# A two-graph network on eight cores: inputs laid out by partition, and fewer transfers ahead of the first products

## The chip, the cores and the metric

The kernel runs on the 8 cores of one Trainium2 chip, each core on its own two of the 16 graphs; no core waits for another. The metric is the time of one execution on the device, in microseconds, of the slowest core.

## The reference, cut to what matters

Per graph there are 512 nodes with 384 features (x) and a 512 x 512 adjacency matrix of zeros and ones. All in float32:

```
h = relu(layernorm(x));  x = x + L0(h, adj)      # two layers, softmax attention
h = relu(layernorm(x));  x = x + L1(h, adj)      # two layers, explicit exp attention
L0 layer: a = softmax(h h^T / sqrt(384)) * adj, rows divided by their sums
          ctx = upper(a) (h Wl^T + bl) + diag(a) (h Ws^T + bs) + lower(a) (h Wr^T + br)
          h = relu(layernorm(ctx) * g + beta)
L1 layer: u = h (h W_left^T)^T above and on the diagonal, h (h W_right^T)^T below, / sqrt(384)
          a = exp(u) * adj, rows divided by their sums;  ctx = a (h W_lin^T + b_lin)
          h = relu(layernorm(ctx) * a + b)
```

## The kernel before, in words

One core holds both of its graphs in SBUF all the time: x, the adjacency and its transpose, each as four row tiles of 128 nodes (tile t is rows 128 t to 128 t + 127, one row per partition). Every product is done in three parts (high by high, high by low, low by high), so each operand is split: ScalarE rounds it to a high part, VectorE or GpSimd subtracts to get the low part.

The order of all work is a written list, ORDER, of stages (name, graph, layer), which each engine walks through for itself; semaphores hold the engines together. The first stages are X 0 and X 1 (statistics of the input x), T (transposes of the normalised h), E (scores), F (values and exponentials), H and K (context). The change touches only the beginning.

The beginning, for graph 0. VectorE waits for x tile t, takes its statistics (line 894), copies and aggregates them (lines 899 and 901), adds epsilon (line 904); GpSimd takes the inverse root (line 1315); for tiles 0 and 1 VectorE makes the offset (line 909) and ScalarE normalises (line 767); for tiles 2 and 3 VectorE normalises by itself (line 920). The statistics of all four tiles come first on VectorE, in the order 0, 1, 2, 3. TensorE transposes each normalised tile (line 558), ScalarE rounds it with the relu (line 771), VectorE makes the low part (line 926). Then TensorE computes the scores, high parts first: row 0 needs tile 2, and row 1 needs tile 3, the last one (line 507), then the low parts (lines 518 and 519), then the first values with the first weight matrix (line 478). Until the first tile is there, TensorE runs 13 products of zeros (line 461) to be kept at work.

ScalarE rounds weight matrix 0 after its four roundings of h and matrix 1 in the score stage (line 705), GpSimd splits them (line 1305). Statistics of graph 1's x follow on VectorE after graph 0's low parts.

Loads: ScalarE issues x tiles 1 and 3 of graph 0. SP issues tiles 0 and 2, waits until tile 1 is in, and issues weight matrices 0 and 1 (line 391), the four tiles of graph 1's x (line 400), the transposed adjacency of graph 0 (line 440), matrix 2, three biases, and the rest. Each transfer of x has a semaphore of its own. In memory x, adjacency and weights are row after row; a tile's 128 rows go to 128 partitions, and of a larger input each partition takes rows that are 128 apart.

Of the kernel before, what the change touches and what calls it, by code (L numbers as in the profile page):

```python
# [26 lines left out]
P = 128  # L27
# [13 lines left out]
W_SLOTS, RAW_SLOTS = 4, 3  # L41
# [50 lines left out]


def program(nc, x, adj, adj_t, wl, bl, ws, bs, wr, br, ln_w, ln_b, w_left, w_right, w_lin, b_lin, ln_a, ln_b2, norm_t, out):
    B, S, D = x.shape
    NT, NC = S // P, D // P
    DX = D + 2
    SCALE = float(D) ** -0.5
    AFTER = 1
# [1 line left out]
    TILES = range(NT)  # L101
# [76 lines left out]
    with ExitStack() as ctx:  # L178
        def sb(name, shape, dt=F32):
            return ctx.enter_context(nc.sbuf_tensor(name, shape, dt))  # L180

        def signal(name, k, step=1):
            return Signal(ctx, nc, name, k, step)
# [4 lines left out]
        xs = [sb(f"x{b}", [P, NT, D]) for b in range(B)]  # L188
        adjs = [sb(f"adj{b}", [P, NT, S]) for b in range(B)]
        adjt = [sb(f"adjT{b}", [P, NT, S]) for b in range(B)]  # L190
# [25 lines left out]
        wraw = sb("wraw", [P, RAW_SLOTS, NC, D])  # L216
# [23 lines left out]
        xvec = {k: sb("x" + k, [P, B, 2, NT]) for k in ("va", "root", "off")}  # L240


        x_in = [[ctx.enter_context(nc.semaphore(f"x_in{b}_{t}")) for t in TILES] for b in range(B)]
        adj_in = [ctx.enter_context(nc.semaphore(f"adj_in{b}")) for b in range(B)]
        adjt_in = [ctx.enter_context(nc.semaphore(f"adjT_in{b}")) for b in range(B)]
        w_raw = [signal(f"w_raw{r}", [k for k in range(len(MATRICES)) if k % RAW_SLOTS == r], 16) for r in range(RAW_SLOTS)]
# [130 lines left out]
        def by_rows(a):  # L377
            return a.rearrange("(t p) s -> p t s", p=P)
# [4 lines left out]
        @block.sync  # L383
        def _(sp):
            def load_raw(k):
                l, s = MATRICES[k]
                if k >= RAW_SLOTS:

                    sp.wait_ge(w_split.sem, w_split.at(k - RAW_SLOTS))
                w = ((wl, wr, ws) if l in SOFT else (w_left, w_right, w_lin))[s][l % 2]  # L390
                sp.dma_start(wraw[:, k % RAW_SLOTS], w.rearrange("(c p) o -> p c o", p=P)).then_inc(w_raw[k % RAW_SLOTS].sem, 16)

            def load_bias(s, l):
                b = ((bl, br, bs) if l in SOFT else (None, None, b_lin))[s][l % 2:l % 2 + 1, :]
                sp.dma_start(bias[:, s, :], b.partition_broadcast(P)).then_inc(bias_in[s].sem, 16)

            def load_x(b, tiles):
                rows = by_rows(x[b])
                for t in tiles:
                    sp.dma_start(xs[b][:, t, :], rows[:, t, :]).then_inc(x_in[b][t], 16)  # L400

            def run(s, b, l):
                if s == "F" and b == 0 and l in (0, 2):
                    if l == 2:

                        sp.wait_ge(affine_done.sem, affine_done.at((1, 1, NT - 1)))
                    g_, b_ = (ln_w, ln_b) if l == 0 else (ln_a, ln_b2)
                    sp.dma_start(gb[:, 0, :], g_[1:2, :].partition_broadcast(P)).then_inc(gb_in.sem, 16)
                    sp.dma_start(gb[:, 1, :], b_[1:2, :].partition_broadcast(P)).then_inc(gb_in.sem, 16)
                for k in SPLIT_IN.get((s, b, l), ()):  # L410
                    if k + RAW_SLOTS < len(MATRICES):
                        load_raw(k + RAW_SLOTS)
                if s == "K" and b == 1 and l < LAYERS - 1:

                    used = right_bias_done if l in SOFT else ctx_done
                    sp.wait_ge(used.sem, used.at((1, l, NT - 1)))
                    for w in range(3):
                        if w == 2 or l + 1 in SOFT:
                            load_bias(w, l + 1)
                if (s, b, l) in RESIDUAL_IN and RESIDUAL_IN[(s, b, l)][1] == LAYERS - 1:  # L420
                    store(RESIDUAL_IN[(s, b, l)][0])

            def store(b):
                rows = by_rows(out[b])

                order = [0, 3, 1] if (b, LAYERS - 1) == LAST else TILES
                for t in order:
                    if t in DIRECT and (b, LAYERS - 1) == LAST:
                        sp.wait_ge(direct_resid_done.sem, direct_resid_done.at((b, LAYERS - 1, t)))
                    else:  # L430
                        sp.wait_ge(resid_done.sem, resid_done.at((b, LAYERS - 1, t)))
                    sp.dma_start(rows[:, t, :], xs[b][:, t, :]).then_inc(stored, 16)

            load_x(0, (0, 2))

            sp.wait_ge(x_in[0][1], 16)
            load_raw(0)
            load_raw(1)
            load_x(1, TILES)
            sp.dma_start(adjt[0][:, :, :], by_rows(adj_t[0])).then_inc(adjt_in[0], 16)  # L440
            load_raw(2)
            for s in (2, 0, 1):
                load_bias(s, 0)
            sp.dma_start(adjt[1][:, :, :], by_rows(adj_t[1])).then_inc(adjt_in[1], 16)
            sp.dma_start(gbt[:, :, :, :], norm_t).then_inc(gbt_in, 16)
            for b in range(B):
                sp.dma_start(adjs[b][:, :, :], by_rows(adj[b])).then_inc(adj_in[b], 16)
            for s in ORDER:
                run(*s)
            store(1)  # L450

            sp.wait_ge(stored, B * NT * 16)
# [3 lines left out]
        def _(pe):  # L456
# [25 lines left out]
            def split_product_late(dst, terms, lo_ready):  # L482

                for i, (shi, slo, rhi, _) in enumerate(terms):
                    pe.matmul(dst, shi, rhi, start=(i == 0), stop=False)  # L485
                    pe.matmul(dst, slo, rhi, start=False, stop=False)  # L486
                lo_ready()
                for i, (shi, _, _, rlo) in enumerate(terms):
                    ins = pe.matmul(dst, shi, rlo, start=False, stop=(i == len(terms) - 1))  # L489
                return ins  # L490
# [40 lines left out]
            def rows_times_w(job, t, s):  # L531
                _, b, l, _ = job
                dst = open_bank(job)
                cols, w = slice(t * P, (t + 1) * P), slot(l, s)
                split_product(dst[:, 0:D], [(hthi[b][:, c, cols], htlo[b][:, c, cols], whi[:, w, c, :], wlo[:, w, c, :])
                                            for c in range(NC)]).then_inc(full[job[0]].sem, 1)
# [160 lines left out]
        def _(act):  # L697
# [165 lines left out]
                    if k not in (1, 2):  # L863
                        round_w(k)

            rows = by_rows(x[0])
            for t in (1, 3):
                act.dma_start(xs[0][:, t, :], rows[:, t, :]).then_inc(x_in[0][t], 16)
            for s in ORDER:
                run(*s)  # L870

# [2 lines left out]
        def _(dve):  # L874
# [13 lines left out]

            def stats_x(b, ph, t):
                if ph == 0:  # L890
                    dve.wait_ge(x_in[b][t], 16)
                else:
                    dve.wait_ge(resid_done.sem, resid_done.at((b, 1, t)))
                dve.bn_stats(xstats[:, t, :], xs[b][:, t, :]).then_inc(xstats_done.sem, 1)
# [215 lines left out]
            def run(s, b, l):  # L1110
# [3 lines left out]
                if (s, b) == ("X", 0):  # L1114
                    for t in TILES:
                        stats_x(0, 0, t)
                        aggregate_x(0, 0, [t])
                        if 1 <= t <= 2:
                            offset_x(0, 0, [t - 1], t - 1)
                    for t in TILES[2:]:  # L1120
                        first_normalised(t)
                    for t in TILES:
                        first_lo(t)
                if (s, b) == ("X", 1):
                    for t in TILES:
                        stats_x(1, 0, t)
                    aggregate_x(1, 0, TILES)
                    offset_x(1, 0, TILES)

                    dve.wait_ge(full["T"].sem, full["T"].at((*FIRST, NT - 1)))  # L1130
                    normalise_input(1, TILES)
# [155 lines left out]
            for side in range(2):  # L1287
                rows = slice(side * NT, (side + 1) * NT)
# [176 lines left out]
_TRANSPOSED = ("L0_gnn_Wl", "L0_gnn_Ws", "L0_gnn_Wr", "L1_gnn_W_lin")  # L1465
# [32 lines left out]
```

## Time and profile before

| What | us |
|---|---|
| Median of 3 runs | 325.1 (324.84 to 325.44) |
| The profiled execution | 325.01 |
| Its span on the slowest core | 323.2 |
| Spans of the eight cores | 322.5, 323.2, 322.7, 323.0, 322.9, 323.2, 322.3, 322.6 |
| TensorE busy in the span | 312.6 (97%) |
| VectorE, ScalarE, GpSimd busy | 229.7, 145.0, 144.3 |

The span goes from the first to the last instruction of a core; the device time also holds what lies around it. Positions in time below are microseconds from a core's start of span. Matmuls are pipelined, so "busy" says that TensorE had work, not that it worked at its peak.

### The profile page before, as it was taken

How to read it: one execution, taken by the hardware profiler on the slowest of the kernel's cores; microseconds unless marked ns; L12 is line 12 of the kernel's file. 1: busy time of each engine (PE TensorE's matmuls, PEld its weight loads, DVE VectorE, ACT ScalarE, POOL GpSimd, SP SyncE). 2: the span in 40 equal slices, each digit the busy share in tenths (PEclk: the TensorE clock that was granted, in tenths of full speed). 3: DMA queues.
4: the chain of work that ended last, by engine and by line, in shares of the span. 5: the costliest groups of instructions: out<-in, count | busy, mean ns of one | idle time of the engine just before them, and what ended most of it. 6: DMA issues, size and time to landing. Idle time of an engine off the chain costs nothing.

```text
span 323.2 us, 4975 instructions; the slowest of 8 cores (322.3 to 323.2 us)
## 1 busy us (share of the span) xinstructions
PE 312.6 (97%) x1812; PEld 298.9 (92%) x1812; DVE 229.7 (71%) x613; ACT 145.0 (45%) x268; POOL 144.3 (45%) x161
## 2 busy tenths in 40 slices
PE   7999999999999999999999999999999999999990
PEld 5899999999998999999989999899998999889990
DVE  5799793885869986999978865445464464568676
ACT  2665306537186724738052480523925246152520
POOL 3562111108400362937524562605893077173745
PEclk9999999999999999999999999999999999999998
DMA  6999720000640011002313000000000000002002
GB/s 189 310 244 301 237 73 0 2 0 3 153 66 2 0 22 56 0 2 63 77 35 43 8 0 0 2 0 0 2 17 9 2 0 2 0 1 99 0 0 97
DMA packets 11111, 17.09 MB, mean 53 GB/s; under 512 B 848, under 2 KB 9040, under 8 KB 11088
## 3 DMA queue, kind: packets, MB, share of 16 engines
q1 hardware_dynamic: 10656, 16.20, 18.6%
q10 hardware_dynamic: 432, 0.59, 0.6%
q8 instruction: 14, 0.23, 0.3%
q14 instruction: 9, 0.07, 0.1%
HBM read 15.21 MB, written 1.57 MB: 52 GB/s over the span
## 4 chain that ended last, share of the span: by engine, by line
PE 92%; DVE 3%; DMA 2%; POOL 1%; ACT 1%; issue 0%; DVEq 0%; SPq 0%; POOLq 0%
PE bank L478 78%; PE bank L580 2%; PE bank L519 2%; PE bank L518 2%; PE bank L507 2%; DMA x<-in_x 2%; PE bank L545 1%; PE bank L649 1%; DVE bank L950 1%; PE bank L676 0%; PE bank L678 0%; PE bank L677 0%; PE bank L489 0%; PE bank L485 0%; PE bank L486 0%
## 5 line engine op out<-in xcount | busy, mean ns | idle before, releaser
L478 PE MATMUL bank<-whi,hThi 128*128 128x384 f32 x192 | 65.1, 339 | 0.3 <-DVE vlo L878 0.3
L478 PE MATMUL bank<-whi,hTlo 128*128 128x384 f32 x192 | 64.5, 336 | 0.0
L478 PE MATMUL bank<-wlo,hThi 128*128 128x384 f32 x192 | 64.5, 336 | 0.0
L1305 POOL TENSOR_TENSOR wlo<-wraw,whi 128x1152 fp32r<-128x1152 f32 x12 | 32.0, 2678 | 20.7 <-ACT whi L705 20.7
L478 PEld LDWEIGHTS bank<-whi,hThi 128*128 128x128 f32 x192 | 36.1, 188 | 1.2 <-DVE vlo L878 1.0
L790 ACT ACTIVATE vhi<-bank 128x512 fp32r<-128x512 f32 x24 | 14.2, 595 | 51.0 <-PE bank L478 51.0
L478 PEld LDWEIGHTS bank<-wlo,hThi 128*128 128x128 f32 x192 | 36.1, 188 | 0.2
L478 PEld LDWEIGHTS bank<-whi,hTlo 128*128 128x128 f32 x192 | 36.1, 188 | 0.0
L1423 POOL TENSOR_TENSOR e<-e,lower 128x128 f32<-128x128 f32 x16 | 11.4, 714 | 42.7 <-DVE e L1208 28.5
L478 PE MATMUL bank<-hThi,wlo 128*128 128x512 f32 x72 | 28.4, 394 | 0.0
L478 PE MATMUL bank<-hThi,whi 128*128 128x512 f32 x72 | 28.4, 394 | 0.0
L478 PE MATMUL bank<-hTlo,whi 128*128 128x512 f32 x72 | 28.4, 394 | 0.0
L478 PE MATMUL bank<-vhi,attThi 128*128 128x386 f32 x80 | 27.5, 344 | 0.0
L1140 DVE TENSOR_TENSOR vlo<-bank,vhi 128x512 fp32r<-128x512 f32 x24 | 16.4, 686 | 15.4 <-ACT vhi L790 15.4
L478 PE MATMUL bank<-vlo,attThi 128*128 128x386 f32 x80 | 27.0, 338 | 0.0
L478 PE MATMUL bank<-vhi,attTlo 128*128 128x386 f32 x80 | 27.0, 338 | 0.0
L478 PE MATMUL bank<-vhi,hTlo 128*128 128x384 f32 (+1 forms) x84 | 26.2, 312 | 0.0
L478 PE MATMUL bank<-vhi,hThi 128*128 128x384 f32 (+1 forms) x84 | 26.2, 312 | 0.0
L478 PE MATMUL bank<-vlo,hThi 128*128 128x384 f32 (+1 forms) x84 | 26.2, 312 | 0.0
L829 ACT ACTIVATE e<-e 128x512 f32<-128x512 f32 x16 | 10.1, 634 | 30.2 <-POOL e L1423 30.2
L1310 POOL TENSOR_TENSOR attTlo<-e,attThi 128x512 fp32r<-128x512 f32 x16 | 21.8, 1371 | 1.3 <-ACT attThi L760 1.3
L878 DVE TENSOR_TENSOR vlo<-bank,vhi 128x384 fp32r<-128x384 f32 x32 | 17.4, 550 | 6.7 <-ACT vhi L713 6.7
(181 smaller groups left out, 793.1 us busy)
## 6 DMA issues: line engine op xcount, KB each, us to landing
adjT<-in_adj_t SPq DMA_DIRECT2D x2, 1024.0 KB, 12.2
adj<-in_adj SPq DMA_DIRECT2D x2, 1024.0 KB, 17.2
out_dram<-x SPq DMA_DIRECT2D x7, 192.0 KB, 2.1
x<-in_x SPq DMA_DIRECT2D x6, 192.0 KB, 6.6
wraw<-in_L_gnn_Wl SPq DMA_DIRECT2D x2, 576.0 KB, 12.0
wraw<-in_L_gnn_Wr SPq DMA_DIRECT2D x2, 576.0 KB, 11.2
wraw<-in_L_gnn_Ws SPq DMA_DIRECT2D x2, 576.0 KB, 11.3
wraw<-in_L_gnn_W_left SPq DMA_DIRECT2D x2, 576.0 KB, 4.3
```

The lines of the kernel that those rows point to most:

```text
L478: ins = pe.matmul(dst, a, c, start=(k == 0), stop=(k == last))
L507: pe.matmul(blocks_of(dst[:, :], row), hthi[b][:, c, to], blocks_of(hthi[b][:, c, :], row), start=(c == 0), stop=False)
L518: pe.matmul(out, hthi[b][:, c, to], blocks_of(htlo[b][:, c, :], row), start=False, stop=False)
L519: ins = pe.matmul(out, htlo[b][:, c, to], blocks_of(hthi[b][:, c, :], row), start=False, stop=(c == NC - 1))
L580: ins = pe.transpose(dsts[c][:, t * P:(t + 1) * P], n[:, t, c * P:(c + 1) * P], ident[:, :])
L790: act.activation(mhi[:, i, :], source_of("M", b, l, i)[:, :], ACT.Copy).then_inc(mhi_done.sem, 1)
L829: act.activation(e[:, t, :], e[:, t, :], ACT.Exp, scale=SCALE).then_inc(exp_done.sem, 1)
L878: dve.tensor_tensor(dst, source_of("V", b, l, i)[:, 0:D], hi.bitcast(F32), ALU.subtract).then_inc(vlo_done.sem, 1)
L1140: dve.tensor_tensor(mlo[:, i, :], source_of("M", b, l, i)[:, :], mhi[:, i, :].bitcast(F32), ALU.subtract).then_inc(mlo_done.sem, 1)
L1305: pool.tensor_tensor(wlo[:, slot(l, s)], wraw[:, k % RAW_SLOTS], whi[:, slot(l, s)].bitcast(F32), ALU.subtract).then_inc(w_split.sem, 1)
L1310: pool.tensor_tensor(atlo[:, t, :], e[:, t, :], athi[:, t, :].bitcast(F32), ALU.subtract).then_inc(alo_done.sem, 1)
L1423: pool.tensor_tensor(blk, blk, lower[:, t, :], ALU.add).then_inc(scores_done.sem, 1)
```

## The change

On the host, x, adjacency, its transpose and all weights are rearranged so that what one partition gets is one contiguous piece. SP's wait ahead of weight matrix 0 is gone. Tiles 2 and 3 of graph 0's x come in one transfer from SP (tile 3 came from ScalarE), with one semaphore; graph 1's x comes in one transfer with one semaphore, on which each of its four statistics waits. Biases, gains and outputs are as they were.

```diff
@@ host @@
+    def by_partition(a):
+        return a.reshape(a.shape[0], -1, P, a.shape[-1]).transpose(0, 2, 1, 3)
@@ SyncE @@
-                sp.dma_start(wraw[:, k % RAW_SLOTS], w.rearrange("(c p) o -> p c o", p=P)).then_inc(w_raw[k % RAW_SLOTS].sem, 16)
+                sp.dma_start(wraw[:, k % RAW_SLOTS], w).then_inc(w_raw[k % RAW_SLOTS].sem, 16)
...
-                rows = by_rows(x[b])
                 for t in tiles:
-                    sp.dma_start(xs[b][:, t, :], rows[:, t, :]).then_inc(x_in[b][t], 16)
+                    sp.dma_start(xs[b][:, t, :], x[b][:, t, :]).then_inc(x_in[b][t], 16)
+
+            def load_second_x():
+
+                sp.dma_start(xs[1][:, :, :], x[1][:, :, :]).then_inc(x_in[1][0], 16)
...
-            load_x(0, (0, 2))
-
-            sp.wait_ge(x_in[0][1], 16)
+            load_x(0, (0,))
+            sp.dma_start(xs[0][:, 2:NT, :], x[0][:, 2:NT, :]).then_inc(x_in[0][2], 16)
             load_raw(0)
             load_raw(1)
-            load_x(1, TILES)
-            sp.dma_start(adjt[0][:, :, :], by_rows(adj_t[0])).then_inc(adjt_in[0], 16)
+            load_second_x()
+            sp.dma_start(adjt[0][:, :, :], adj_t[0]).then_inc(adjt_in[0], 16)
             load_raw(2)
@@ ScalarE @@
-            rows = by_rows(x[0])
-            for t in (1, 3):
-                act.dma_start(xs[0][:, t, :], rows[:, t, :]).then_inc(x_in[0][t], 16)
+            act.dma_start(xs[0][:, 1, :], x[0][:, 1, :]).then_inc(x_in[0][1], 16)
@@ VectorE, statistics of x @@
-                    dve.wait_ge(x_in[b][t], 16)
+                    dve.wait_ge(x_in[b][0 if b else min(t, 2)], 16)
```

## Rows read from the trace of the kernel before

**Rows 1.** The page: busy time of each engine; TensorE's line of the 40 slices.

```profile
PE 312.6 (97%) x1812; PEld 298.9 (92%) x1812; DVE 229.7 (71%) x613; ACT 145.0 (45%) x268; POOL 144.3 (45%) x161
...
PE   7999999999999999999999999999999999999990
```

**Rows 2.** The list of cores: span and mean granted clock of four of them.

```profile
core 0: 322.5 us, clock 0.994
core 1: 323.2 us, clock 0.995
...
core 6: 322.3 us, clock 0.993
core 7: 322.6 us, clock 0.995
```

**Rows 3.** The chain of waits of core 1, its beginning: start us, length us, what.

```profile
1.21 5.64 DMA x<-in_x
...
11.40 1.50 PE bank L507 x9
```

**Rows 4.** The chain of waits, beginning: core 0, then core 7.

```profile
0.79 3.17 DMA x<-in_x
...
4.05 0.57 DVE xstats L894
...
6.08 0.51 DVE xstats L894
...
10.53 1.50 PE bank L507 x9
...
4.25 0.57 DVE xstats L894
...
10.81 1.50 PE bank L507 x9
```

**Rows 5.** The timeline: statistics of tiles 0 and 2 on core 1, then core 6.

```profile
3.60 0.56 DVE L894 BATCH_NORM_STATS2 xstats<-x 128x6 f32<-128x384 f32 x1 [1.86 <-DMA x<-in_x]
...
6.88 0.56 DVE L894 BATCH_NORM_STATS2 xstats<-x 128x6 f32<-128x384 f32 x1 [1.26 <-DMA x<-in_x]
...
5.91 0.56 DVE L894 BATCH_NORM_STATS2 xstats<-x 128x6 f32<-128x384 f32 x1 [0.38 <-DMA x<-in_x]
...
10.43 1.30 PEld L507 LDWEIGHTS bank<-hThi 128*128 128x128 f32 x9 [0.37 <-ACT hThi L771]
```

**Rows 6.** Stretches (last: clock, DMA share, GB/s): three of core 1, three of core 0.

```profile
1.00:3.50 2.50, 2.00 (x5) 1.63 (x6) 0.73 (x11) 1.28 (x1) 1.06 (x5) 1.00 0.57 165
2.50:3.00 0.50, 0.50 (x3) 0.38 (x2) 0.00 (x0) 0.49 (x1) 0.00 (x0) 1.00 1.11 390
3.50:5.00 1.50, 1.50 (x5) 1.21 (x4) 1.33 (x5) 0.00 (x0) 0.20 (x1) 1.00 0.89 238
...
1.00:3.50 2.50, 2.00 (x5) 1.61 (x6) 0.74 (x11) 1.28 (x1) 1.06 (x5) 1.00 0.48 158
5.00:7.00 2.00, 1.10 (x6) 0.61 (x5) 1.86 (x11) 0.71 (x1) 1.12 (x2) 1.00 0.72 151
12.00:50.00 38.00, 38.00 (x232) 37.92 (x230) 34.04 (x80) 15.21 (x33) 13.56 (x9) 1.00 0.80 231
```

**Rows 7.** Line 868, tiles 1 and 3 from ScalarE: landing on core 1.

```profile
DMA to landing us min/median/max: 2.9/4.4/5.8
```

**Rows 8.** The timeline of core 1: issues by SP.

```profile
3.74 0.38 SPq L391 DMA_DIRECT2D wraw<-in_L_gnn_Wl  x1
...
4.69 2.42 SPq L400 DMA_DIRECT2D x<-in_x  x4
```

**Rows 9.** Core 1: split and first use of matrix 0; core 0: graph 1's statistics.

```profile
12.48 2.68 POOL L1305 TENSOR_TENSOR wlo<-wraw,whi 128x1152 fp32r<-128x1152 f32 x1 [2.77 <-ACT whi L705]
...
16.44 1.56 PE bank L478 x9
...
13.94 2.10 DVE L894 BATCH_NORM_STATS2 xstats<-x 128x6 f32<-128x384 f32 x4 [2.74 <-DMA x<-in_x]
```

More of the change, by code:

```diff
@@ L94, in program @@
 def program(nc, x, adj, adj_t, wl, bl, ws, bs, wr, br, ln_w, ln_b, w_left, w_right, w_lin, b_lin, ln_a, ln_b2, norm_t, out):
-    B, S, D = x.shape
-    NT, NC = S // P, D // P
+    B, _, NT, D = x.shape
+    S, NC = NT * P, D // P
     DX = D + 2
@@ L240, in program @@
         xvec = {k: sb("x" + k, [P, B, 2, NT]) for k in ("va", "root", "off")}
-        x_in = [[ctx.enter_context(nc.semaphore(f"x_in{b}_{t}")) for t in TILES] for b in range(B)]
+        x_in = [[ctx.enter_context(nc.semaphore(f"x_in{b}_{t}")) for t in range(1 if b else 3)] for b in range(B)]
         adj_in = [ctx.enter_context(nc.semaphore(f"adj_in{b}")) for b in range(B)]
@@ L443, in _ @@
                 load_bias(s, 0)
-            sp.dma_start(adjt[1][:, :, :], by_rows(adj_t[1])).then_inc(adjt_in[1], 16)
+            sp.dma_start(adjt[1][:, :, :], adj_t[1]).then_inc(adjt_in[1], 16)
             sp.dma_start(gbt[:, :, :, :], norm_t).then_inc(gbt_in, 16)
             for b in range(B):
-                sp.dma_start(adjs[b][:, :, :], by_rows(adj[b])).then_inc(adj_in[b], 16)
+                sp.dma_start(adjs[b][:, :, :], adj[b]).then_inc(adj_in[b], 16)
             for s in ORDER:
@@ L1482 @@
         a = _np.asarray(inputs[name])
-        shared[name] = _np.ascontiguousarray(a.transpose(0, 2, 1) if name in _TRANSPOSED else a)
+        a = a.transpose(0, 2, 1) if name in _TRANSPOSED else a
+        shared[name] = _np.ascontiguousarray(by_partition(a) if a.ndim == 3 else a)
     norms = _np.stack([_np.asarray(inputs[k])[0] for k in ("L0_gnn_ln_w", "L0_gnn_ln_b", "L1_gnn_ln_a", "L1_gnn_ln_b")])
@@ L1490 @@
         own = slice(core * PER_CORE, (core + 1) * PER_CORE)
-        given = {"x": x[own], "adj": adj[own], "adj_t": adj[own].transpose(0, 2, 1), **shared}
+        given = {"x": by_partition(x[own]), "adj": by_partition(adj[own]),
+                 "adj_t": by_partition(adj[own].transpose(0, 2, 1)), **shared}
         maps.append({f"in_{k}": _np.ascontiguousarray(a) for k, a in given.items()})
```

## The prediction

> **What bounds the kernel now.** The page comes first [rows 1]: TensorE is busy 312.6 of 323.2 us, in every slice of the span but the first (digit 7) and the last. The second view is the list of cores [rows 2]: the granted clock is 0.995 of full on core 1, so TensorE runs at the upper of its two levels, 2.4 GHz, and time can only come out of stretches in which it has nothing to do. The time is that of the slowest core, and the eight spans differ by 0.9 us although all run the same program. The third view, the chain of waits of the slowest core, core 1, says why [rows 3]: it waits 5.64 us for tile 2 of the first x, which lands at 6.86; then VectorE takes statistics, GpSimd the root, VectorE normalises tile 3, TensorE transposes, ScalarE rounds, and at 11.40 TensorE starts the last nine score products. From there the chain is TensorE without a gap: on core 0 it is busy 38.00 of the 38.00 us between 12 and 50 [rows 6].
>
> The same chain on the other cores gives a natural experiment, and the whole sum rests on it. Call H the start of those nine products (line 507). Core 1: H = 11.40, span 323.2. Core 0: 10.53, 322.5 [rows 4]. Core 7: 10.81, 322.6 [rows 4]. Core 6: 10.43, 322.3 [rows 5]. Span less H is 311.8, 312.0, 311.8, 311.9. After H everything costs 311.9 us within 0.1, whatever came before. So the question is only what happens to H on the slowest core.
>
> H has two possible causes. If tile 2 is late, H is its statistics plus a fixed chain: 11.40 - 6.88 = 4.52 on core 1 [rows 3, 5], 10.43 - 5.91 = 4.52 on core 6 [rows 5]. If tile 2 is early, VectorE is not ready for it, and H counts from tile 0: core 0 waits only for tile 0 (landed at 3.96, statistics at 4.05), takes tile 2 at 6.08 straight after the others' small steps, and H = 4.05 + 6.48 = 10.53; core 7: statistics at 4.25, H = 10.81, which is + 6.56 [rows 4]. So H = the larger of (tile 2 ready + 4.5) and (tile 0 ready + 6.5). Statistics of tile 0 start at 3.60 on core 1 [rows 5] and half a microsecond later on cores 0 and 7. That is why core 1, which gets its first tile earliest, ends last: VectorE has been idle for 1.26 us when tile 2 lands [rows 5].
>
> **The change part by part.** Sum in the terms of the profiled execution: 325.01 us against a span of 323.2, so 1.8 us lie around the span; it is 0.1 under the median of 325.1.
>
> 1. *Tiles 2 and 3 of x in one transfer on SP's queue.* Until now tile 2 is SP's second transfer and tile 3 is ScalarE's second. Tile 3 lands last: the larger of the two landings of line 868 is 5.8 us after an issue at about 1.2, so 7.0, on core 1 [rows 7]. Tile 2 now has to wait for both. Upper bound, if the data moves as before: ready at 7.0 on core 1, H = 11.5, 0.1 later. Lower bound: 197 KB of tile 0 and as much of tile 1 are in at 3.6 to 4.2, and core 1 moves 390 GB/s at its best in this stretch [rows 6], so 393 KB more take 1.0 us and are in at 4.6 to 5.2, before VectorE can take them (tile 0 ready + 2.0, that is 5.6 to 6.2). Then H is set by tile 0 on all cores. Bytes say which is nearer: core 1 moves 165 GB/s x 2.5 us + 238 x 1.5 = 412 + 357 = 769 KB by 5.0, of the 786 KB that the first x has [rows 6]; what lands at 6.86 is a tail of 2% of the bytes. With both tiles in one transfer ahead of the weights in the same queue, I take the tail as shorter by at least 0.7 us, so that it lands by 6.2 everywhere: nearer to the lower bound, because nearly all bytes are there by 5.0 even now.
>
> The Trainium skill weighs against this: HBM Reference, Latency, gives 0.2 us on average and 2 us at high load for one access. The tail on core 1, 5.0 to 6.86, agrees with the second figure; by that rule, as an estimate, a busy memory keeps a tail of 2 us on the joined transfer too, which lands at 7.0, and the sum becomes 325.2 instead of 324.5.
>
> 2. *No wait ahead of the first weight load.* SP stands until tile 1 is in and issues the weights at 3.74 on core 1 [rows 8]. One issue takes about 0.4 us there, and SP has two ahead, so the weights go out at about 1.7 and 2.1, some 2 us sooner. The gain on the weights themselves is nothing: ScalarE rounds the first matrix only after its four roundings of h, GpSimd splits it at 12.48 for 2.68, done at 15.16, and TensorE takes it at 16.44, 1.3 us later [rows 9]. ScalarE's turn moves with H, so this cover moves along; a weight matrix may be about 1 us later than ScalarE is ready for it before TensorE waits, and it will be earlier than now. The cost is contention: 590 KB per matrix now queue right behind x. Bounds: nothing below zero, since the weights are not waited for now, and, if they stretch the tail of x, the price of rival C. I take nothing, because in the queue they stand behind x.
>
> 3. *The second x in one transfer, three issues fewer.* SP spent 2.42 us on the four [rows 8], now at most 0.7; everything behind (transposed adjacency, third matrix, biases) goes out some 3.5 us sooner in all. Worth nothing: VectorE waits for the whole second x instead of its first tile, but on core 0 it waited 2.74 us for it, until 13.94 [rows 9], and TensorE still had 38.00 busy of 38.00 us [rows 6]. Core 0's span is among the shortest. Cover: TensorE has graph 0's value products to do meanwhile. If VectorE were kept beyond that cover, each us would count in full; 2.74 us does not reach it, and the joined transfer is queued sooner than the four were.
>
> 4. *Inputs laid out by partition.* No instruction changes. Rows become 3 KB for tiles 2 and 3, 4.6 KB for weights and 8 KB for adjacency, where a packet now carries 1.5 to 2 KB. At 1.5 KB core 1 already reaches 390 GB/s [rows 6], so I count no gain in rate; below nothing, tile 0 and tile 1 become strided reads of 1.5 KB rows, which may cost or gain what tile 0's landing differs between cores, 0.5 us.
>
> Sum: the slowest cores become those with a late tile 0 (0 and 7 kind). H = 10.8 in place of 11.40, span 10.8 + 311.9 = 322.7, and 322.7 + 1.8 = 324.5 us.
>
> **The rivals.**
>
> *B, the joined transfer still binds.* It lands at 6.5 to 7.0, as tile 3 does today. For it: the tail after 5.0 is not made of bytes, and joining makes tile 2 wait for tile 3. Against: cores 0 and 7 do not show it. H = 11.0 to 11.5, time 324.7 to 325.2, taken as 325.0.
>
> *C, slower: the weights run into x.* The rate is poor just where the first weights flow: core 0 gets 151 GB/s from 5.0 to 7.0 [rows 6]. Brought forward by the missing wait, that stretch meets tiles 2 and 3. On core 0 786 - 158 x 2.5 = 391 KB are then still to come at 3.5 [rows 6]; at 151 GB/s that is 2.6 us, so 6.1, plus a tail of up to 1.9 as on core 1 (5.0 to 6.86): landing 7.2 to 8.0, H = 11.7 to 12.5, time 325.4 to 326.2, taken as 325.8. It decides from a landing later than 6.9; for a loss of 0.2% it must be later than 7.5. Against it: weights stand behind x in the same queue.
>
> *D, tile 0 gains too.* If fewer transfers and another layout let tile 0 land at 3.5 on all cores, H = 3.6 + 6.5 = 10.1, time 323.8. For it: core 1 has it at 3.60 today [rows 5]. Against: nothing is taken out ahead of tile 0.
>
> The Trainium skill, DMA: Bandwidth & Descriptors, Anatomy of one DMA, fits a transfer with 2.0 us plus its bytes at 436 GB/s. By that estimate tile 0, issued at 0.8, lands at 3.25 and the joined tiles at 4.1, and the time would be 323.5. The trace does not agree for the tiles as they are: 3.17 us for tile 0 on core 0 and 5.64 us for tile 2 on core 1, 197 KB each.
>
> **How the numbers follow.** Forecast 0.42, B 0.25, C 0.17, D 0.16. The predicted time is the forecast's, 324.5, whose own spread is 324.2 to 324.8. About 0.2% (0.65 us) is what a measurement of this kernel can tell from no change: faster means under 324.45, slower over 325.75. Faster: somewhat under half of the forecast's case and all of D, 0.36. Slower: over half of C and a little of B, 0.13. The rest, 0.51, is within. The range goes from D's 323.8 to 325.7, which leaves out half of C.
>
> **What would show it.** Right: in the chain of waits of every core the only transfer is the one of tile 0; VectorE's third statistics start 2.0 us after the first with no idle time; H at 10.8 or less on the slowest core; span less H still 311.9. Step 1 is wrong if the third statistics wait for the joined transfer, and landing times say by how much. Step 2 is wrong if the rate between 3.5 and 7 us falls below today's, or if ScalarE's first rounding of a matrix waits for its load and TensorE for the split. Step 3 is wrong if TensorE has a gap between 12 and 50 us. Step 4 is wrong if tile 0 lands at another time than 3.5 to 4.2, or if the rates rise clearly above 390 GB/s. The whole account is wrong if span less H moves by more than 0.2.

## The result, and the profile after

The changed kernel takes 325.55 us against 324.94 (medians of 13 executions each on one chip), a ratio of 1.0017 with a 95% interval of 1.0009 to 1.0024. A second pair on another chip gave 325.58 against 325.12, ratio 1.0017 (1.0009 to 1.0026). The change costs about 0.6 us, while the forecast of 324.5 lay 0.6 below the 325.1 known for the kernel before: inside the range, but on the other side. (One execution of the 13 took 364 us, with four cores at a granted clock of 0.82 to 0.87; ratios and the means below leave such ones out.)

The page of the changed kernel: busy time of each engine, TensorE's 40 slices, and the DMA line.

```profile
PE 311.9 (96%) x1812; PEld 298.2 (92%) x1812; DVE 229.3 (71%) x613; ACT 144.8 (45%) x268; POOL 144.4 (45%) x161
...
PE   6899999999999999999999999999999999999991
...
DMA packets 5927, 17.09 MB, mean 53 GB/s; under 512 B 784, under 2 KB 3600, under 8 KB 5392
```

The layout did what it says: 11,111 packets before, 5,927 now. The span of the profiled execution is 0.5 us longer. The page of [rows 1] is that of core 5, which shares the longest span with core 1. Core 1, whose page this is, had TensorE busy for 312.2 us and began with the digits 7 and 8. So on the same core TensorE is busy 0.3 us less, the first slice fell from 7 to 6, and no other slice got lower: the loss lies at the very beginning. The list of cores (span, mean granted clock):

```profile
core 0: 323.4 us, clock 0.994
core 1: 323.7 us, clock 0.992
core 2: 323.1 us, clock 0.993
core 3: 322.5 us, clock 0.995
core 4: 323.0 us, clock 0.993
core 5: 323.6 us, clock 0.993
core 6: 323.0 us, clock 0.997
core 7: 322.8 us, clock 0.996
```

Core 0 ran 0.9 us longer than in [rows 2], core 6 0.7, core 1 0.5. The chain of waits of core 1 (start us, length us, what), which answers to [rows 3], and its timeline (in brackets: idle time before, and what ended it), which answers to [rows 5] and [rows 8]:

```profile
1.23 6.17 DMA x<-in_x
...
7.42 0.57 DVE xstats L894
...
11.39 0.50 ACT hThi L773
...
11.93 1.50 PE bank L509 x9
```

```profile
4.82 0.56 DVE L894 BATCH_NORM_STATS2 xstats<-x 128x6 f32<-128x384 f32 x1 [3.08 <-DMA x<-in_x]
7.42 0.56 DVE L894 BATCH_NORM_STATS2 xstats<-x 128x6 f32<-128x384 f32 x1 [0.56 <-DMA x<-in_x]
...
1.70 0.42 SPq L391 DMA_DIRECT2D wraw<-in_L_gnn_Wl  x1
2.63 0.46 SPq L403 DMA_DIRECT2D x<-in_x  x1
```

Three readings. SP now issues the first weight matrix at 1.70 instead of 3.74, and the second x right behind the weights, both as foreseen. Tile 0's statistics start at 4.82 on this core instead of 3.60 [rows 5]. The joined transfer lands 6.17 us after its issue, at 7.40, and H (the start of the nine score products, now line 509) is 7.42 + 4.51 = 11.93, so the rule "third statistics + 4.5" holds. So does, on average, the other half of the prediction's arithmetic: span less H is 311.7 to 312.0 on six cores of the changed kernel and 312.3 on cores 0 and 4, in the mean 311.9 (312.0 before). In the mean of the cores the loss is in front of H, in x arriving late.

By timelines of all eight cores: statistics of tile 0 start at 3.91 to 5.04 (3.50 to 4.25 before), the third statistics at 6.12 to 7.42 (5.91 to 6.88 before), H at 10.63 to 11.93 (mean 11.19; before 10.82).

The stretches of core 1 (from, to; length; busy time of PE, PEld, DVE, ACT, POOL; clock; DMA share; GB/s), which answer to [rows 6]:

```profile
1.00:3.50 2.50, 2.00 (x5) 1.61 (x6) 0.74 (x11) 1.28 (x1) 1.06 (x5) 1.00 0.56 129
3.50:5.00 1.50, 1.50 (x6) 1.17 (x5) 0.18 (x1) 0.00 (x0) 0.00 (x0) 1.00 1.01 255
5.00:7.00 2.00, 1.23 (x6) 0.67 (x4) 1.71 (x9) 0.11 (x1) 0.70 (x2) 1.00 1.02 223
...
12.00:50.00 38.00, 38.00 (x231) 37.92 (x232) 33.35 (x80) 15.72 (x33) 13.59 (x9) 1.00 0.75 215
```

TensorE has no gap between 12 and 50 us, as before. Core 1 now receives 129 GB/s up to 3.50, where it received 165. After that it receives no less than before: 255 against 238 up to 5.00, and 223 against 224 up to 7.00.

### The profile page after: what moved, and what is told of

It reads as the page before. It is cut to its first block, busy times and chain, and to the rows that moved or that the text cites. A ratio compares the mean times of both kernels' runs of the same rounds, so it can differ in the third digit from the quotient of the medians.

```text
span 323.7 us, 4971 instructions; the slowest of 8 cores (322.5 to 323.7 us)
## 1 busy us (share of the span) xinstructions
PE 311.9 (96%) x1812; PEld 298.2 (92%) x1812; DVE 229.3 (71%) x613; ACT 144.8 (45%) x268; POOL 144.4 (45%) x161
## 2 busy tenths in 40 slices
DMA packets 5927, 17.09 MB, mean 53 GB/s; under 512 B 784, under 2 KB 3600, under 8 KB 5392
## 4 chain that ended last, share of the span: by engine, by line
PE 92%; DVE 3%; DMA 2%; POOL 1%; ACT 1%; issue 0%; DVEq 0%; SPq 0%; POOLq 0%
PE bank L480 78%; PE bank L582 2%; PE bank L520 2%; PE bank L521 2%; PE bank L509 2%; DMA x<-in_x 2%; PE bank L547 1%; PE bank L651 1%; DVE bank L950 1%; PE bank L678 0%; PE bank L680 0%; PE bank L679 0%; PE bank L491 0%; PE bank L488 0%; PE bank L487 0%
## 5 line engine op out<-in xcount | busy, mean ns | idle before, releaser
L1395 POOL TENSOR_TENSOR hTlo<-hTf,hThi 128x512 fp32r<-128x512 f32 x12 | 15.7, 1315 | 14.4 <-ACT hTf L788 13.9
```

The costliest lines, as they stand in the source:

```text
L1395: pool.tensor_tensor(htlo[b][:, c, :], htf[:, relu_done.index[(b, l, c)] % HRING, :], hthi[b][:, c, :].bitcast(F32), ALU.subtract).then_in ...
```

## The experiments

**What is measured.** The question is a difference of 0.3 us and less, on a time that is the slowest of eight cores. The ratio resolves 0.1%, 0.3 us. Sharper is the span averaged over all eight cores and all runs, less the same for the kernel before on the same chip: its standard error is 0.04 to 0.12 us. It is called the mean difference below. The changed kernel has +0.34 (error 0.07) in the second comparison; for the first, the spans of the kernel before are on record for its profiled execution alone, so there is none. Beside it stand three starts read from the timelines of a run's one profile: tile 0's statistics, as the mean of the four cores that get it earlier and of the four that get it later (the earlier and the later one of each pair of cores: 0 and 1, 2 and 3, 4 and 5, 6 and 7), and the third statistics (tile 2), mean of eight. One profile scatters: the kernel before, profiled twice, shows tile 0 at 3.55 and 4.11, then 3.67 and 4.08, third 6.30 and 6.27, but the third statistics of one unchanged kernel have differed by 0.36 (the runs with x's layout alone, below).

So a start read from one profile supports a mean difference, and does not replace it. All in one table, then one by one.

| kernel | mean difference, us | ratio (95%) | tile 0, earlier / later | third |
|---|---|---|---|---|
| before | 0 | 1 | 3.55 / 4.11 | 6.30 |
| changed | none | 1.0017 (1.0009–1.0024) | 4.02 / 4.75 | 6.67 |
| changed, again | +0.34 | 1.0017 (1.0009–1.0026) | 4.04 / 4.47 | 6.55 |
| layout alone | -0.17 | 1.0003 (.9994–1.0011) | 4.00 / 4.54 | 6.29 |
| no wait alone | +0.35 | 1.0009 (.9995–1.0023) | 3.69 / 4.95 | 6.90 |
| join of tiles 2, 3 alone | +0.16 | 1.0008 (.9999–1.0016) | 3.73 / 4.25 | 6.81 |
| second x in one alone | +0.18 | 1.0019 (1.0009–1.0030) | 3.80 / 4.36 | 6.49 |
| changed, wait put back | -0.10 | 1.0009 (.9999–1.0020) | 4.00 / 4.40 | 6.23 |
| changed, tiles 2, 3 apart | +0.15 | 1.0005 (.9997–1.0014) | 4.02 / 4.35 | 6.74 |
| changed, second x in four | +0.33 | 1.0032 (1.0020–1.0044) | 4.12 / 4.73 | 7.26 |
| one matrix ahead of the wait | +0.31 | 1.0015 (1.0005–1.0025) | 3.82 / 4.42 | 6.93 |
| wait for all of x | +0.39 | 1.0033 (1.0021–1.0045) | 3.73 / 4.38 | 6.16 |
| weights, adjacency layout | +0.04 | 1.0010 (.9996–1.0023) | 3.77 / 4.37 | 6.53 |
| x's layout | -0.18 | .9997 (.9984–1.0010) | 4.11 / 4.38 | 6.21 |
| x's layout, again | -0.18 | .9996 (.9983–1.0010) | 4.16 / 4.43 | 6.57 |
| SP issues all of x | -0.07 | 1.0004 (.9995–1.0012) | 3.60 / 3.87 | 6.38 |
| that with x's layout | +0.05 | 1.0002 (.9993–1.0011) | 3.56 / 3.92 | 6.43 |
| that, wait on tile 0 | -0.07 | .9999 (.9991–1.0008) | 3.50 / 3.82 | 6.59 |

### The parts one by one

**The layout alone**: every input by partition, with the accesses that follow (`x[b][:, t, :]` for `by_rows(x[b])[:, t, :]`, `w` for its rearrangement, and so on); issues and waits as before.

> The kernel before with the host layout alone: four tiles in four transfers and the wait stay. H is the start of the last nine score products. Before, tile 0's statistics start at 3.83 us and H is 10.82 as means of the eight cores; in the changed kernel 4.39 and 11.19, most of it on cores 1, 5 and 6, whose tile 0 comes 1.2 to 1.5 later. Theory L (layout: 1.5 KB pieces that lie 6 KB apart are slower to fetch): tile 0 at 4.3 or later here, H near 11.2, time 325.4 to 325.6. Theory W (the weights, let out early, run into x) and theory J (the joined transfer with its 3 KB pieces runs beside tile 0): tile 0 at 3.8, H at 10.8, time 324.9 as before.

Measured: -0.17. The average core gains, the time (slowest core) does not tell it from no change. Tile 0's statistics come 0.4 later, as theory L had it, but H stays at 10.8, as the other two had it: the third statistics start only 2.0 us after the first, where the kernel before has 2.5 between them. Two cores still wait for tile 2, where five did.

**No wait alone.**

```diff
             load_x(0, (0, 2))
-            sp.wait_ge(x_in[0][1], 16)
             load_raw(0)
```

> The kernel before without SP's wait ahead of the first weight load, nothing else. Theory W: tile 0 or the third statistics later than before by some 0.4 us in the mean (tile 0 at 4.2 or later, H 11.2), time 325.4 to 325.6 or more. Theories L and J: as before, tile 0 at 3.8, H 10.8, 324.9.

Measured: +0.35 (error 0.05), as much as the changed kernel loses in all. The third statistics move from 6.30 to 6.90, and tile 0 comes 0.85 later on the later core of each pair. The stretches show both cores of one pair; core 4, the later one, first in the kernel before, then without the wait:

```profile
2.50:3.00 0.50, 0.50 (x3) 0.38 (x2) 0.00 (x0) 0.50 (x1) 0.00 (x0) 1.00 0.98 329
3.00:3.50 0.50, 0.50 (x3) 0.40 (x2) 0.00 (x0) 0.00 (x0) 0.00 (x0) 1.00 1.06 387
```

```profile
2.50:3.00 0.50, 0.50 (x3) 0.38 (x2) 0.00 (x0) 0.50 (x1) 0.00 (x0) 1.00 0.80 197
3.00:3.50 0.50, 0.50 (x3) 0.41 (x2) 0.00 (x0) 0.00 (x0) 0.00 (x0) 1.00 1.01 378
```

Core 5, its partner, again before and then without the wait:

```profile
2.50:3.00 0.50, 0.50 (x3) 0.38 (x2) 0.00 (x0) 0.49 (x1) 0.00 (x0) 1.00 1.02 369
3.00:3.50 0.50, 0.50 (x3) 0.40 (x2) 0.00 (x0) 0.00 (x0) 0.00 (x0) 1.00 0.59 151
```

```profile
2.50:3.00 0.50, 0.50 (x3) 0.38 (x2) 0.00 (x0) 0.50 (x1) 0.00 (x0) 1.00 0.93 350
3.00:3.50 0.50, 0.50 (x3) 0.40 (x2) 0.00 (x0) 0.00 (x0) 0.00 (x0) 1.00 0.92 329
```

With the wait, core 5 goes down to 151 GB/s between x and the weights; without it, it keeps 329 GB/s, with the weights already issued behind x. Core 4 gets less earlier, in the half microsecond from 2.50. The Trainium skill, HBM Reference, Specifications, says that the two cores of a domain share its bandwidth. These rows show no such exchange between the two: where core 4 fell to 197, core 5 moved 350 against 369, and where core 5 rose to 329, core 4 moved 378 against 387. Each core's time counts from its own start, and no run had one core of a pair alone, so how the weights make tile 0 late is not shown.

**Tiles 2 and 3 joined, alone**, with rows as before.

```diff
-            load_x(0, (0, 2))
+            load_x(0, (0,))
+            sp.dma_start(xs[0][:, 2:NT, :], by_rows(x[0])[:, 2:NT, :]).then_inc(x_in[0][2], 16)
...
-            for t in (1, 3):
+            for t in (1,):
...
-                    dve.wait_ge(x_in[b][t], 16)
+                    dve.wait_ge(x_in[b][t if b else min(t, 2)], 16)
```

> The kernel before with tiles 2 and 3 in one transfer from SP; rows as before in memory, the wait and the rest stay. Theory J: tile 0 later (4.3), H near 11.2, time 325.4 to 325.6. Theories L and W: tile 0 at 3.8; the third statistics wait for both tiles, which costs 0 to 0.1 on cores where tile 3 came last: 324.9 to 325.1. If the joined transfer helps as I predicted, H falls to 10.5 and the time to 324.5.

Measured: +0.16 (error 0.06). All eight cores wait for the joined transfer at their third statistics (five did for tile 2), and these start at 6.81 instead of 6.30. The chain of core 2:

```profile
1.21 5.78 DMA x<-in_x
...
7.01 0.57 DVE xstats L895
```

**The second x in one transfer, alone.**

```diff
-            load_x(1, TILES)
+            sp.dma_start(xs[1][:, :, :], by_rows(x[1])).then_inc(x_in[1][0], 16)
...
-                    dve.wait_ge(x_in[b][t], 16)
+                    dve.wait_ge(x_in[b][0 if b else t], 16)
```

> The kernel before with the second x in one transfer and one semaphore, nothing else. By my step 3 nothing changes (mean span within 0.1 of before) although its statistics start later than the mean of 13.0 us. If the cover is thinner than I thought, cores whose second x comes after 16 us lose 0.5 to 1.0, as core 2 did in the changed kernel with the wait (second x at 16.18, span less H 312.9): mean span 0.1 to 0.3 above.

Measured: +0.18 (error 0.04), slower by its ratio too. The statistics of the second x start at 15.40 on average and at 17.16 on core 4, and span less H is 312.6 to 312.7 on cores 1, 4 and 7. The timeline of core 4 shows the way from there to TensorE:

```profile
17.16 1.94 DVE L894 BATCH_NORM_STATS2 xstats<-x 128x6 f32<-128x384 f32 x4 [5.58 <-DMA x<-in_x]
...
19.86 1.02 POOL L1315 TENSOR_TENSOR xroot<-xva,half 128x4 f32<-128x4 f32 x1 [5.00 <-DVE xva L904]
...
20.84 2.66 POOL L1305 TENSOR_TENSOR wlo<-wraw,whi 128x1152 fp32r<-128x1152 f32 x1
...
23.55 0.44 PE L478 MATMUL bank<-whi,hThi 128*128 128x384 f32 x1 [0.71 <-POOL wlo L1305]
```

GpSimd stands in front of graph 1's root for 5.00 us; the split of the second weight matrix is queued behind that root, and TensorE waits 0.71 us for it.

### The changed kernel with one part undone

**The wait put back** (`sp.wait_ge(x_in[0][1], 16)` ahead of `load_raw(0)`).

> The changed kernel with the wait for tile 1 put back ahead of the first weight load. Theory W: tile 0 back at 3.8 and H at 10.8 or less in the mean, time 324.5 to 324.9. Theories L and J: H stays near 11.2, time 325.4 to 325.6.

Measured: -0.10, so 0.44 less than the changed kernel (error 0.10). Third statistics at 6.23. It keeps a price of its own: the second x is late again (statistics at 15.02 on average, 16.18 on core 2, where span less H is 312.9). The time shows nothing of the gain, 1.0009.

**The changed kernel and the kernel before, once more**, on another chip and, for the kernel before, for a second profile.

> The changed kernel once more, unchanged, beside the others on one chip, with every core's span in every run. Measure: the span averaged over cores and runs, 323.04 for the kernel before on the first chip (layout alone 322.87, wait removed alone 323.39, tiles joined alone 323.20, changed kernel with the wait 322.94). If the three edits add up, it is 323.04 - 0.17 + 0.35 + 0.16 = 323.38; if the layout takes the cost out of the join (smaller number of pieces), nearer to 323.2. Time 325.5 to 325.8.

> The kernel before once more, for a second profile: how much of tile 0's start (3.83 us in the mean of the cores in the first profile, 4.32 without the wait, 4.27 with the layout) is chance from one execution to the next. If chance is large it is at 4.1 or later here and the third statistics at about 6.3 to 6.5; if the wait's removal moves tile 0, it is near 3.8 again.

Measured: +0.34 again, and the profiles in the table; they are what the scatter above is taken from.

**Tiles 2 and 3 apart again** in the changed kernel.

```diff
-            load_x(0, (0,))
-            sp.dma_start(xs[0][:, 2:NT, :], x[0][:, 2:NT, :]).then_inc(x_in[0][2], 16)
+            load_x(0, (0, 2))
```

and ScalarE issues tiles 1 and 3.

> The changed kernel with tiles 2 and 3 in a transfer each again (tile 2 from SP, tile 3 from ScalarE), by partition in memory, no wait. Theory J: mean span 0.15 to 0.3 below the changed kernel, H 0.2 to 0.3 earlier than its 11.19. Theory W alone: the same as the changed kernel within 0.1, since the weights leave just as early.

Measured: +0.15, 0.19 less than the changed kernel (error 0.09): by this the join costs as much inside the change as alone. The one profile does not show it: the third statistics start at 6.74 on average, where the changed kernel has 6.67 and 6.55, with cores 4 and 7 at 7.6.

**The second x in four transfers again** in the changed kernel (`load_x(1, TILES)` and its four semaphores).

> The changed kernel with the second x in four transfers and four semaphores again. Span less H is 311.95 in both profiles of the changed kernel, so the join should cost nothing there: mean span 0.34 above before as with the changed kernel, within 0.08. If the joined second x is part of its loss: 0.16 above or less.

Measured: +0.33 (error 0.12, from five executions), as the changed kernel; the time is even above it, 1.0032 against 1.0017. The statistics of the second x start at 12.73 on average instead of 14.32 and that brings nothing: in the changed kernel the one transfer leaves SP 2 us sooner than in the run of it alone, and no core's second x is as late as there (15.16 at most in the two profiles of the changed kernel, 17.16 alone).

### What the wait protects

**A longer wait**: SP waits for tiles 1, 2 and 3 before the weights.

```diff
-            sp.wait_ge(x_in[0][1], 16)
+            for t in (1, 2, 3):
+                sp.wait_ge(x_in[0][t], 16)
```

> The kernel before with a stricter wait: SP issues the first weights only when tiles 1, 2 and 3 are all in. Theory W (the weights' traffic delays the last pieces of tiles 2 and 3): third statistics start at 6.1 or earlier in the mean instead of 6.30, with no or little wait for the transfer, and H falls to 10.6. What it costs: the first weights leave some 2 us later and ScalarE or TensorE may wait for them; span less H then grows by 0.3 to 1.5 from 311.95. Theory S (the tail of a transfer is slow by itself): third statistics stay at 6.3 and H at 10.8.

Measured: +0.39. The third statistics start 2.10 us after the first instead of 2.5: with no weights behind x little is left of the tail on tile 2 (four cores still wait for it, but briefly), and mean H falls to 10.67. But now the weights are late. The timeline of core 1, ScalarE rounding the first matrix, and TensorE:

```profile
13.17 1.17 ACT L706 ACTIVATE whi<-wraw 128x1152 fp32r<-128x1152 f32 x1 [2.23 <-DMA wraw<-in_L_gnn_Wl]
...
17.12 0.44 PE L479 MATMUL bank<-whi,hThi 128*128 128x384 f32 x1 [1.08 <-POOL wlo L1306]
```

ScalarE waits 2.23 us for the load and TensorE 1.08 us for the split. The wait on tile 1 stands between two losses.

**One matrix ahead of the wait.**

```diff
-            sp.wait_ge(x_in[0][1], 16)
             load_raw(0)
+            sp.wait_ge(x_in[0][1], 16)
             load_raw(1)
```

> The kernel before with the wait put between the first and the second weight matrix: 590 KB behind x instead of none (before) or all (wait removed, where tile 0 came at 3.7 on early and 4.95 on late cores, mean span 0.35 above before). If any traffic behind x that keeps the early core's engines full takes from its neighbour: tile 0 of the late cores at 4.6 to 5.0 and mean span 0.2 to 0.35 above. If it takes the whole queue of loads: near 4.1 and 0 to 0.1.

Measured: +0.31. One matrix of 590 KB behind x costs as much as two and all that follows. Third statistics at 6.93, all eight cores waiting for tile 2 there. How early the weights go matters, though: here the first matrix goes at 1.7, while in the last run of the next section it goes at 3.6 on average, 0.7 sooner than in the run that it is compared with, and that costs nothing that can be measured.

### The layout, taken apart

**Weights and adjacency only**, then **x only**, and x only once more.

> The kernel before with the partition layout for weights and adjacency only; both x stay in rows. In pairs of neighbouring cores one gets tile 0 early and one late: 3.6 and 4.1 us in the kernel before, 4.0 and 4.5 with the whole layout. Theory X (the strided reads of x make tile 0 late): 3.6 and 4.1 here. Theory P (the larger pieces behind it do): 4.0 and 4.5 here. The whole layout also took away the wait for tile 2 on the early cores (third statistics 2.1 us after the first, not 2.8); if that comes from the weights' larger pieces it stays here, H falls to 10.5 and the mean span to 0.4 below before.

> The kernel before with the partition layout for x only; weights and adjacency stay in rows. Theory X: tile 0 at 4.0 and 4.5. Theory P: 3.6 and 4.1. Mean span: equal to before or up to 0.3 above by X, since tile 0 costs 0.4 and nothing is gained; as before by P.

> The kernel before with x alone by partition, a second time. If its gain is real: mean span 0.1 to 0.25 below before, no core waits for tile 2 again, H 10.7, time 0.1 to 0.3 below before and 0.5 to 0.6 below the changed kernel. If it was chance: mean span within 0.05 of before, and some cores wait for tile 2.

Measured: +0.04 for weights and adjacency; -0.18 (error 0.08) and -0.18 (0.07) for x. So x's layout is the one part that gives something, in the average core. In the first profile no core waited for tile 2; in the second four did, and the third statistics start at 6.57 instead of 6.21. So it is not shown that the gain comes from tile 2. The chain of core 5 in the first:

```profile
0.79 3.63 DMA x<-in_x
4.51 0.57 DVE xstats L892
...
6.54 0.48 DVE xstats L892
```

This is the pattern that the forecast wanted on every core: a wait for tile 0 only, and the third statistics 2.0 us later. It starts from a tile 0 at 4.51, though, and H is 10.97 there, the latest of the eight, against 11.40 and 11.29 in the two profiles of the kernel before. In the second profile the latest H is 11.84. The ratios are .9997 and .9996, no change that can be measured.

**The order of the tiles.** SP issues all four tiles of x in order and ScalarE none; with rows, with x's layout, and with the wait on tile 0 instead of tile 1.

```diff
-            load_x(0, (0, 2))
+            load_x(0, TILES)
...
```

> The kernel before with all four tiles of the first x issued by SP in the order 0, 1, 2, 3, none by ScalarE, so that tile 0 shares the DMA engines with no other tile; the wait for tile 1 stays. If the way of the first tile is bound by the bytes that flow beside it, tile 0 is 0.3 to 0.5 earlier (3.2 and 3.7), H 10.3 to 10.5, mean span 0.3 to 0.5 below before and the time 0.3 below. If it is bound by latency, tile 0 stays at 3.6 and 4.1, tile 2 and 3 come a little later and the time is the same.

> Kernel before with x by partition in memory (alone: no core waits for tile 2, mean span 0.18 below before, tile 0 at 4.1 on the early and 4.4 on the late cores) and all tiles of the first x issued by SP in order (alone: tile 0 at 3.6 and 3.9, but tile 2 waited for, mean span 0.07 below). If they add up: tile 0 at 3.8 to 4.0, no wait for tile 2, H 10.3 to 10.5, mean span 0.4 to 0.5 below before and the time 0.3 to 0.4 below. If the strided reads only shift the tiles' shares: H 10.7, mean span 0.2 below, time as before.

> As e13, but the first weights wait for tile 0 instead of tile 1. Theory W says that what flows behind x hurts only while tile 0 is on its way: then H as in e13 and weights and second x 0.3 to 0.5 us sooner, span less H 312.0 on all cores. If it hurts tiles 1 to 3 too: third statistics wait on several cores, H 0.2 to 0.4 later than in e13.

Measured: -0.07, +0.05, -0.07 (errors 0.05, 0.07, 0.05): nothing. Tile 0 does come first (later cores 3.82 to 3.92 instead of 4.1 to 4.4), but tile 2, now third in the queue, takes what was won. Core 1 with rows:

```profile
1.69 5.35 DMA x<-in_x
7.06 0.57 DVE xstats L891
```

x's layout, worth -0.18 with two queues, is worth +0.12 here (0.05 + 0.07, error 0.09): its gain was seen only where two queues issue. The wait on tile 0 lets the first weights go at 3.6 us on average, against 4.2 with the wait on tile 1 and 4.0 in the kernel before, and the mean span is no worse for it. No experiment's time lies below that of the kernel before by more than its interval.

## Why the prediction was right or wrong

**The frame held on average.** H is the third statistics + 4.5 or tile 0 + 6.5, and the span is H + 311.9 (mean 311.94 in the changed kernel, 311.98 and 311.96 in the two profiles of the kernel before). On cores 0 and 4 of the changed kernel it is H + 312.3, more than the 0.2 that the prediction allowed; why is not known. With the measured H of core 1, 11.93, the sum gives 323.8; measured 323.7. It fails in two places that the prediction left out. One is a late second x: at 16.00 to 17.16 us it goes with 312.6 to 312.9 on four cores, though two others at 16.0 and 16.1 kept 311.8 and 312.1, and core 0 of the run in which SP issues all of x has 313.1 with 15.57. The other is a TensorE that idles long before H (last section).

**Step 2, no wait: here the forecast failed.** "Nothing below zero" for the gain on the weights themselves was right, and for the contention both of its bounds were named; the value taken was nothing, "because in the queue they stand behind x". Measured in the mean of the cores: +0.35 alone, and -0.44 when the wait is put back. Weights that stand behind x in SP's queue still delay it: with one matrix behind x the third statistics go from 6.30 to 6.93, and with none until x is in, their distance from tile 0 falls to 2.10. The sign that the prediction named for this, a rate between 3.5 and 7 us below the old one, did not show: core 1 moved 255 and 223 GB/s against 238 and 224, and core 0 moved 231 from 5.0 to 7.0, where rival C started from 151. On core 0 more bytes flowed, and x still landed later: its third statistics start at 6.53 instead of 6.01. This was rival C, at chance 0.17. Its direction is right, and so is its landing on the slowest core (7.40 on core 1, 7.2 to 8.0 given; core 4 had it at 6.20). Its size is somewhat too large for the sum of the change (+0.7 us given, +0.6 in the time, and that with the join's share in it), and its place is incomplete: it priced tiles 2 and 3 only, while tile 0 is late too, by 0.85 us on the later core of each pair.

**Step 1, the join: the tail was mis-sized.** It was to shrink "by at least 0.7" and let both tiles land by 6.2 everywhere, which was the whole of the forecast gain. With the join alone the third statistics start 0.5 later, 6.81 instead of 6.30, and the join costs +0.16 alone and 0.19 in the changed kernel. The upper bound of the step (7.0 on core 1) was the value to take; rival B described it. The argument from bytes ("nearly all bytes are there by 5.0") was weak and did not help. The stretches count every transfer, the weights issued at 3.74 too, and on core 4 the same sum gives 641 KB by 5.0, 82% of x; and the statistics wait for the last piece, whatever is there before it. The Trainium skill, DMA: Bandwidth & Descriptors, Rules for kernel authors, advises to coalesce many small transfers. Here, with tiles of 197 KB, both joins were at best free: +0.16 and +0.18 alone, 0.19 and about 0 in the changed kernel. The same section of the Trainium skill says that spreading transfers over issuing engines brings no bandwidth; the run in which SP issues all of x agrees, with -0.07.

What the prediction weighed from the Trainium skill, HBM Reference, Latency, came closer than the step did: 2 us at high load, as an estimate, put the joined transfer at 7.0. It came at 6.5 to 7.0 alone (7.0 on core 2) and at 6.2 to 7.4 on the cores of the changed kernel that waited for it. No run here shows that latency is the reason. The fit in the prediction's last rival, 2.0 us plus the bytes at 436 GB/s, is given in the Trainium skill, DMA: Bandwidth & Descriptors, Anatomy of one DMA, for transfers that GpSimd issues; here SP and ScalarE issue x, and the joined tiles took 5.0 to 6.2 us where it gives 2.9.

**Step 3, the second x: right in the changed kernel, wrong as a rule.** "Worth nothing" held there. The cover that was named, TensorE's products of graph 0 against VectorE's wait, is not the one that decides. In the kernel before with this edit alone the second x is late enough that GpSimd, held at graph 1's root, brings the second weight split late, and 0.18 is lost. The step named no queue but VectorE's.

**Step 4, the layout: no gain in rate, as said, but not nothing.** In the layout's runs tile 0's statistics start 0.4 to 0.6 us later on the earlier cores of each pair, and the average core still gains, -0.17 with the whole layout and -0.18 with x's alone. The strided reads were given 0.5 us either way, which is about what they cost. The weights' and the adjacency's layout gave +0.04, no change.

**The sum.** -0.17 (layout), +0.35 (wait), +0.16 (join), 0 (second x, in its place) make +0.34, with an error of 0.10; measured +0.34 (0.07). That the two agree to the last digit is luck; that they agree is not. The forecast had about -0.6 on the slowest core, from the join alone. The time lost more than the mean, 0.54 us by the means of the executions of the second comparison, since the time is the slowest core: slowest less mean was 0.5 us before and is 0.6 now.

**Left open.** Why the later core's tile 0 needs more of the other traffic to pass before its last piece lands: core 4 had moved about 540 KB by 4.0, when its statistics of tile 0 started, and without the wait 640 KB by 4.90 (rates of its stretches times 0.5 us), with tiles 0 and 1 together 393 KB. In which order the pieces of several transfers go through the DMA engines is not seen in these traces. Why x's layout gives what it gives, and only with two issuing queues, is open too.

## What to carry to other kernels

A wait in front of a load that nobody needs yet can be what keeps an urgent load fast; before it is removed, the bytes that it lets loose have to be priced against the last piece of the urgent transfer, even where they stand behind it in the queue. A join makes its first user wait for its last piece, and here the measured landing time of the later half would have been the value to put in. For effects of a thousandth on eight cores, compare the span averaged over the cores first and the slowest core second: they can disagree.

## What the runs showed of the hardware

TensorE's clock was not expected to matter. Without the wait, core 7 gets its third statistics at 7.67 and TensorE has nothing to do before 9.56. The timeline rows and the stretches of core 7 (columns as above):

```profile
7.67 0.56 DVE L894 BATCH_NORM_STATS2 xstats<-x 128x6 f32<-128x384 f32 x1 [2.15 <-DMA x<-in_x]
...
9.56 0.90 PE L558 MATMUL bank<-ident,n 128*128 128x128 f32 x3 [2.25 <-ACT n L767]
...
8.00:10.00 2.00, 0.43 (x2) 0.44 (x3) 1.86 (x10) 1.08 (x2) 0.76 (x2) 0.81 0.99 313
10.00:11.00 1.00, 1.00 (x6) 0.82 (x5) 0.56 (x3) 0.49 (x1) 0.50 (x1) 0.50 0.99 301
11.00:12.00 1.00, 1.00 (x6) 0.77 (x4) 0.95 (x3) 0.43 (x1) 0.00 (x0) 0.50 1.02 331
12.00:13.00 1.00, 1.00 (x5) 0.89 (x5) 0.82 (x2) 0.85 (x3) 0.00 (x0) 0.66 1.03 360
13.00:14.00 1.00, 1.00 (x8) 1.00 (x8) 1.00 (x3) 0.76 (x1) 0.17 (x1) 1.00 0.97 292
```

After 2.25 us with nothing to do the granted clock is 0.50 of full, 1.2 GHz of 2.4, until about 13. By 7.67 + 4.5 + 311.9 the span would be 324.1; it was 324.7. Two other cores show the same: core 7 of the changed kernel with the second x in four (idle 1.99, span 324.9 where 324.1 follows) and core 4 of the one with tiles 2 and 3 apart (1.47 and smaller gaps ahead of it, 324.8 where 324.0 follows). Others stayed at 1.00: cores 1 and 5 of the changed kernel, idle 1.5 and 1.6 us, and core 7 of the one with tiles 2 and 3 apart, idle 1.7 us. So the length of one gap does not decide it in these runs. Where the clock falls, a late x is paid twice, once in H and once more, 0.6 to 0.8 us.
